# A planned order for the causal attention, and output products of both attentions over full 128 rows instead of half-empty ones

### What is the reference?

```python
h = token_rows(x) + lora_rows(x)
h = h + attn0(layernorm(h))   # rotary, causal
h = h + moe0(layernorm(h))    # 8 experts, the best 2
h = h + attn1(layernorm(h))   # biases, all keys
h = h + moe1(layernorm(h))    # 32 experts, the best 1
# attn0
scores = einsum('bhqd,bhkd->bhqk', q, k) / 4, -inf above the diagonal
out = softmax(scores) @ v            # b h q d
y = out.transpose(0, 2, 1, 3).reshape(B, S, 256) @ Wo.T
# attn1
scores = einsum('bhqd,bhkd->bhqk', Q, K) / 4 + gate * time_bias[clip(k - q)] + is_gate
context = softmax(scores) @ V        # b h q d, transposed (0, 2, 1, 3, 4) with the
y = context.reshape(B, S, 256) @ Wo.T + bo   # batch padded in: rows mix heads and positions
```

### What does the change do?

In both attentions a copy after "norm" moves the 16 channel rows of one half of the data into the idle 16 rows of each head, and the weights are packed to match. In the first attention the halves are two groups of heads; in the second they are positions whose number modulo 4 is 2 or 3. An out job then has half the products. For this the second attention's values product reads `prob` in another order: for one `w`, before, runs of 4 adjacent 32-bit values with 64 bytes from run to run, now single values 64 bytes apart. In the first attention the order of TensorE and VectorE comes from a new class that plays the engines with estimated durations and takes one piece after another, and the copies of the sums move from GpSimd's queue to SyncE's, which waits for each in turn. In the second attention the out jobs come two steps later, and all else of the order and the queues stays.

```diff
@@ -37,15 +37,15 @@
 PARTS_Q = (0, 0, 1, 0, 1, 2)
 PARTS_K = (0, 1, 0, 2, 1, 0)
 PROD = len(PARTS_Q) * HD
-LATEST = (0.75, 0.85)
+LATEST = 0.85


 CG = 32
 V_EXTRA, BAND_EXTRA = 60, 260
 UNITS = 4
 S_SLOTS, PROB_SLOTS = 3, 16
-FOLD_AT, INVERT_AT, STORE_AT, SPREAD_AT = (2, 2), (4, 5), (5, 6), (6, 7)
-NORM_AT, OUT_AT = (8, 8), (8, 9)
+FOLD_AT, INVERT_AT, STORE_AT, SPREAD_AT = 2, 5, 6, 7
+NORM_AT, PACK_AT, OUT_AT = 8, 9, 11
 TURN_LATER = 2
 FIRST_BY = 0.4
 ROW_MAX = 2
@@ -98,6 +98,185 @@
         self.eng.wait_ge(self.sem, self.n)


+class Lanes:
+
+
+    HOP, BACK, FOLD, SPREAD, STORE, PACK = 220, 60, 4000, 7000, 2500, 3000
+    FEED_ACT, FEED_DVE = 600, 1200
+
+    def __init__(self, groups, places, units, s_slots, prob_slots, jobs, width, crossed):
+        self.NG, self.places, self.units, self.jobs = groups, places, units, jobs
+        self.s_slots, self.prob_slots, self.width, self.crossed = s_slots, prob_slots, width, crossed
+        self.NS = len(places) // groups
+        self.order = []
+        self.pe = self.act = self.dve = self.pool = 0
+        self.full, self.done, self.cleared, self.summed = [], [], {}, []
+        self.next_move, self.moved = None, {}
+        self.freed, self.negated, self.turned = [], {}, {}
+        self.maxima = self.turns = self.inverts = self.norms = 0
+        self.inverted, self.normed, self.outs, self.last = {}, {}, [], None
+
+    def pe_time(self, x):
+        kind = x[0]
+        if kind == "score":
+            return max(110, 0.43 * self.width(*x[2:4]))
+        if kind == "pv":
+            return max(250, 1.68 * self.width(*x[2:4]))
+        if kind == "max":
+            qt, j, heads = self.jobs[x[2]]
+            return heads * sum(max(110, 0.43 * min(512, P * (qt + 1) - k)) for k in range(0, P * (qt + 1), 512))
+        return 130 if kind == "turn" else 880
+
+    def dve_time(self, x):
+        if x[0] == "max":
+            qt, j, heads = self.jobs[x[2]]
+            return heads * (78 + 1.042 * P * (qt + 1))
+        return 200 if x[0] == "turn" else 620
+
...
+    def run_sums(self, now):
+
+        while True:
+            g, n = self.inverts, self.norms
+            if g < self.NG and g <= n and (g, 1) in self.moved and self.moved[g, 1] + self.FOLD <= max(self.dve, now):
+                self.dve = max(self.dve, self.moved[g, 1] + self.FOLD) + 400
+                self.inverted[g] = self.dve
+                self.order.append(("invert", g, 0))
+                self.inverts += 1
+            elif (n < g and self.inverted[n] + self.SPREAD <= max(self.dve, now)
+                  and not (n % 2 == 0 and self.outs)):
+                self.dve = max(self.dve, self.inverted[n] + self.SPREAD) + 1150
+                self.normed[n] = self.dve
+                self.order.append(("norm", n, 0))
+                self.norms += 1
+                if n % 2 == 1:
+                    self.outs = [("out", n // 2, i) for i in range(4)]
+            else:
+                return
+
+    def choices(self):
+
+        found, n, p, NJ = [], len(self.full), len(self.summed), len(self.jobs)
+        last = len(self.places) * self.units
+        if n < last:
+            s, u = divmod(n, self.units)
+            g, r, kt = self.places[s]
+            t = self.pe
+            ready = n < self.s_slots or len(self.done) > n - self.s_slots
+            if n >= self.s_slots and ready:
+                t = max(t, self.done[n - self.s_slots] + self.BACK)
+            if s % self.NS == 0 and u == 0:
+                ready = ready and g in self.turned
+                t = max(t, self.turned.get(g, 0) + self.STORE)
+            if ready:
+                found.append((t, ("score", g, r, kt, u)))
+        if p < len(self.places) and len(self.done) >= (p + 1) * self.units:
+            g, r, kt = self.places[p]
+            t = max(self.pe, self.done[(p + 1) * self.units - 1] + self.BACK, self.cleared.get(p, 0) + self.BACK)
+            before = self.places[p - 1][0:2] if kt == 0 and p else None
+            if before in self.moved:
+                t = max(t, self.moved[before] + self.BACK)
+            if before is None or before in self.moved:
+                found.append((t, ("pv", g, r, kt)))
+        begun = self.places[min(n, last - 1) // self.units][0] - (n % (self.NS * self.units) == 0)
+        slot = max(self.pe, self.freed[-2] + self.BACK) if len(self.freed) >= 2 else self.pe
+        g, i = divmod(self.maxima, NJ)
+        more = g < self.NG and g <= begun + 2
+        turn = (max(slot, self.negated[self.turns] + self.BACK), ("turn", self.turns, 0)
+                ) if self.turns in self.negated and self.turns <= begun + 1 else None
+        out = (max(slot, self.normed[2 * self.outs[0][1] + 1] + self.PACK), self.outs[0]) if self.outs else None
+        if turn and turn[0] <= slot:
+            found.append(turn)
+        elif out and (not more or self.last != "out" and out[0] <= self.pe + 100):
+            found.append(out)
+        elif more:
+            found.append((slot, ("max", g, i)))
+        elif turn:
+            found.append(turn)
+        return found
+
+    def rank(self, choice):
+        t, x = choice
+        if x[0] == "score":
+            need = 0 if self.act - self.pe < self.FEED_ACT else 2
+        elif x[0] == "pv":
+            need = 1
+        else:
+            need = -1 if self.dve - self.pe < self.FEED_DVE else 3
+        return round((t - self.pe) / 10), need, t
+
+    def take(self, choice):
+        t, x = choice
+        self.order.append(x)
+        self.pe = t + self.pe_time(x)
+        if x[0] == "score":
+            self.full.append(self.pe)
+        elif x[0] == "pv":
+            self.summed.append(self.pe)
+        else:
+            self.last = x[0]
+            self.dve = max(self.dve, self.pe + self.HOP) + self.dve_time(x)
+            self.freed.append(self.dve)
+            if x[0] == "turn":
+                self.turned[x[1]] = self.dve
+                self.turns += 1
+            elif x[0] == "out":
+                self.dve += 1300 * (x[1] % 2)
+                self.outs.remove(x)
+            else:
+                self.maxima += 1
+                if x[2] == len(self.jobs) - 1:
+                    self.dve += 330
+                    self.negated[x[1]] = self.dve
+
+    def plan(self):
+        total = self.NG * len(self.jobs)
+        while (len(self.summed) < len(self.places) or self.maxima < total or self.turns < self.NG
+               or self.norms < self.NG or self.outs):
+            self.run_act()
+            self.run_sums(self.pe)
+            found = self.choices()
+            if found:
+                self.take(min(found, key=self.rank))
+            elif self.inverts <= self.norms:
+                self.run_sums(self.moved[self.inverts, 1] + self.FOLD)
+            else:
+                self.run_sums(self.inverted[self.norms] + self.SPREAD)
+        return self.order
+
@@ -132,7 +311,7 @@
     t.wqT = [sb(f"wqT{l}", [P, DT, D]) for l in range(2)]
     t.wkT = [sb(f"wkT{l}", [P, DT, D]) for l in range(2)]
     t.wvT = [sb(f"wvT{l}", [P, DT, D]) for l in range(2)]
-    t.woP = [sb(f"woP{l}", [P, HEADS // GH, D]) for l in range(2)]
+    t.woP = [sb(f"woP{l}", [P, 2, D]) for l in range(2)]
     t.bqk = sb("bqk", [P, 2, 2])
     t.bv = sb("bv", [P, D])
     t.bo = sb("bo", [P, D])
...
@@ -222,15 +401,15 @@
                 sp.dma_start(t.bias_strip[:], bass.AP(tensor=strip_dram.tensor, offset=P - 1,
                                                       ap=[[LS - 1, P], [1, STRIP]])).then_inc(strip_in, 16)

-                sp.wait_ge(zeroed, 2)
                 sp.wait_ge(moved, 8)
                 for l in range(2):
                     for gg in range(HEADS // GH):
                         for j in range(GH):

                             d0 = (GH * gg + j) * HD
-                            row, slot = (j, gg) if l == 0 else (gg, j)
-                            sp.dma_start(t.woP[l][32 * row:32 * row + HD, slot, :],
+                            row, low, slot = (j, gg % 2, gg // 2) if l == 0 else (gg, j // 2, j % 2)
+                            at = 32 * row + HD * low
+                            sp.dma_start(t.woP[l][at:at + HD, slot, :],
                                          woT[d0 % P:d0 % P + HD, l, d0 // P, :]).then_inc(placed, 16)
                 sp.wait_ge(near_ready, 1)
                 for s in range(3):
@@ -247,9 +426,6 @@

             @block.gpsimd
             def _(pool):
-                for l in range(2):
-                    pool.memset(t.woP[l][:], 0.0).then_inc(zeroed, 1)
-
                 pool.dma_start(t.key_dram, a["c_key_rows"]).then_inc(key_out, 16)
                 pool.wait_ge(ids_ready, 1)
                 for b in batches:
@@ -799,19 +975,30 @@
         def dve_turn(dve, g, r, bank, aux_free):
             dve.tensor_copy(negmT[:, g % 2, r, :], bank[0:2 * NM, 0:P // 2].bitcast(BF16)).then_inc(aux_free, 1)

-        def fold_sums(pool, g, sem):
-
```

(239 more changed lines are left out.)

16 lines of the change are left out of this document (2 added, 14 removed).

### What did one profiled run look like?

One profiled execution on the slowest core, in us unless ns is written; L12 is line 12 of the kernel. 1 busy time (PEld: TensorE's weight loads), 2 busy tenths in 40 slices (PEclk: granted clock), 3 DMA queues, 4 the chain that ended last, 5 costly groups with the idle time before them and its releaser, 6 DMA issues. The chain is left out here.

```text
span 2887.5 us, 75227 instructions
## 1 busy us (share of the span) xinstructions
PE 2288.2 (79%) x29867; PEld 1516.4 (53%) x29867; DVE 1612.8 (56%) x3766; ACT 1272.9 (44%) x2743; POOL 645.0 (22%) x1060
## 2 busy tenths in 40 slices
PE   4673888888885269999995667999999999983384
PEld 3341344434434269999994332566566665643353
DVE  4595777777753401111113657888777878824743
ACT  0242555555562023333331343666666766760032
POOL 7552233333331711111110000000000000001543
PEclk6786899999996579999997787999999999995587
DMA  4247444444401332342223375242332422205455
GB/s 122 73 146 154 65 69 69 69 69 67 67 21 23 115 108 96 96 154 94 96 93 118 98 219 88 36 73 44 54 59 45 68 47 44 48 15 131 111 165 190
DMA packets 217189, 254.02 MB, mean 88 GB/s; under 512 B 39037, under 2 KB 167373, under 8 KB 216710
## 3 DMA queue, kind: packets, MB, share of 16 engines
q1 hardware_dynamic: 173190, 168.80, 28.3%
q0 software_dynamic: 19776, 44.22, 5.1%
q10 hardware_dynamic: 23872, 36.19, 4.0%
HBM read 276.06 MB, written 87.74 MB: 126 GB/s over the span
## 5 line engine op out<-in xcount | busy, mean ns | idle before, releaser
L1094 ACT ACTIVATE attn_prob<-attn_ps_scores_and_out 128x512 f32<-128x512 f32 (+3 forms) x1792 | 873.7, 556 | 586.7 <-PE attn_ps_scores_and_out L1008 337.4
L788 DVE CUSTOM_DVE_ANT_0 attn_junk<-attn_ps_aux,all_bias_strip 128x1024 bf16<-128x1024 f32 x512 | 610.0, 1222 | 133.2 <-PE attn_ps_aux L769 129.6
L769 PE MATMUL attn_ps_aux<-attn_k_rows,attn_q_rows 96*32 96x512 bf16 (+3 forms) x7168 | 546.1, 374 | 119.6 <-DMA attn_k_rows<-qk_parts 73.4
L1008 PE MATMUL attn_ps_scores_and_out<-attn_q_rows,attn_k_rows 122*32 122x512 bf16 (+4 forms) x7168 | 585.9, 363 | 30.9 <-ACT attn_prob L1094 14.4
L788 DVE CUSTOM_DVE_ANT_0 attn_junk<-attn_ps_aux,attn_mask 128x896 bf16<-128x896 f32 (+7 forms) x512 | 361.4, 752 | 92.6 <-PE attn_ps_aux L769 90.3
L769 PEld LDWEIGHTS attn_ps_aux<-attn_k_rows,attn_q_rows 96*32 96x32 bf16 x7168 | 206.7, 99 | 334.6 <-DVE attn_mx L788 135.5
L1008 PEld LDWEIGHTS attn_ps_scores_and_out<-attn_q_rows,attn_k_rows 122*32 122x32 bf16 (+1 forms) x7168 | 221.5, 97 | 224.6 <-ACT attn_prob L1094 82.1
L1629 ACT ACTIVATE experts_hidden<-experts_ps_hidden,kept_b 128x128 f32<-128x128 f32 x568 | 162.7, 368 | 347.1 <-PE experts_ps_hidden L1582 347.1
L1045 PE MATMUL attn_ps_scores_and_out<-attn_prob,attn_v 128*32 128x256 f32 x4096 | 278.6, 382 | 8.7 <-issue 7.9
L1582 PEld LDWEIGHTS experts_ps_hidden<-experts_xT_tile,experts_w 128*128 128x128 f32 x2272 | 267.5, 194 | 8.1 <-DMA experts_w<-L_ffn_W 4.5
L1582 PE MATMUL experts_ps_hidden<-experts_xT_tile,experts_w 128*128 128x128 f32 x2272 | 267.9, 277 | 4.1 <-DMA experts_w<-L_ffn_W 4.1
(11 more groups left out here) (236 smaller groups left out, 2403.9 us busy)
## 6 DMA issues: line engine op xcount, KB each, us to landing
experts_w<-L_ffn_W ACTq DMA_DIRECT2D x142, 1024.0 KB
qk_parts<-proj_part SPq DMA_DIRECT2D x192, 128.0 KB, 2.4
attn_q_rows<-qk_parts SPq DMA_DIRECT2D x192, 128.0 KB, 4.4
attn_k_rows<-qk_parts SPq DMA_DIRECT2D x192, 128.0 KB, 7.2
v_rows<-proj_v_stage SPq DMA_DIRECT2D x16, 1024.0 KB, 5.2
attn_v<-v_rows SPq DMA_DIRECT2D x32, 512.0 KB, 9.4
combine_y_rows<-y_rows SPq DMA_DIRECT2D x24, 512.0 KB, 8.6
experts_x_tile<-x_rows SPq DMA_DIRECT2D x71, 128.5 KB, 2.1
```

The costliest lines, as they stand in the source:

```text
L769: mm = pe.matmul(cols[c:c + CG, h, k0:k1], qst[g % G][0:PROD, j + h, q:q + CG], kst[g % G][0:PROD, j + h, k0:k1], start=True, stop=True)
L788: ins = dve.tensor_tensor_reduce(junk[:, n % 4, h * w:(h + 1) * w], cols[:, h, 0:w], added, 1.0, NEG, ALU.add, ALU.max, mx[:, g % 2, c + h ...
L1008: mm = pe.matmul(bank[c:c + CG], kst[g % G][0:KS, j, kt * P + c:kt * P + c + CG], qst[g % G][0:KS, j, q0:q1], start=True, stop=True)
L1094: act.activation(prob[:, n % PROB_SLOTS, at:512], psS[:, n % S_SLOTS, at:512], ACT.Exp).then_inc(probs_ready, 1)
```

### How long did it take before?

| | before |
|---|---|
| time, median of 3 runs | 2882.76 us (2880.83 to 2883.08) |
| the profiled execution's own time, its span | 2889.28 us, 2887.5 us |
| busy: TensorE (PE), its weight load (PEld) | 2288.2 us, 1516.4 us |
| busy: VectorE (DVE), ScalarE (ACT), GpSimd (POOL) | 1612.8, 1272.9, 645.0 us |
| first attention (300 to 900 us): PE busy, granted clock | 499.48 of 600 us, 0.95 |
| second attention (1850 to 2550 us): PE busy, granted clock | 678.22 of 700 us, 0.99 |

### What happened to the run time?

New time over old: 1.0283, so slower.

The changed kernel takes 2963.22 us (median of 4, 2959.44 to 2973.38) against 2882.92 us of the kernel before in the same comparison: ratio 1.0283, 95% interval 1.0254 to 1.0311, so some 80 us slower. The two attentions went opposite ways.

A forecast was written before the change was run, and what follows sets the result against it. The prediction took TensorE to bound the second attention (busy 678.22 of 700 us) and to be busiest, but not full, in the first. Its terms, 34 + 27 + 20 - 6 = 75 us less, gave 2808 us, range 2755 to 2900.

The forecast's parts named there:

- the strongest way to a slower kernel: Second attention's values product slowed by single 32-bit values 64 bytes apart: about 2934 us; slower by over 0.2% given 0.21.
- half as long again: Second attention's values product, busy for 251.4 us, slowed by single-value reads: 126 us on top.
- The output products of the first attention: First attention: out products busy for 69.0 us are halved, so 34 us go.
- The order of the first attention: First attention: new order takes back 20 us of the 66 us of waits before max and out products.
- The fear that VectorE would meet the copies of the sums late: First attention: sums' copies stand behind value loads in SyncE's queue; a reason to count only 20 of 66 us.
- The output products of the second attention: Second attention: halving takes 31 us off, 27 counted because part lay beside other products.
- the last packing copy: End of each attention: the last packing copy adds some 3 us, 6 in all.
- The sum without the read order: Whole kernel: 34 + 27 + 20 - 6 = 75 us less, with nothing charged for the new read order.

### Why was the prediction wrong?

**The main cause.** The kernel became 2.83% slower because the values product of the second attention now reads each 32-bit value of the exponentials 64 bytes from the one before, instead of in runs of four adjacent values. Its record went from 382 to 604 ns, its busy time from 278.6 to 494.0 us, in a stage in which TensorE had been busy for 678.22 of 700 us. With the old order alone put back into the changed kernel it took 2796.39 us, ratio 0.9657 to the kernel before; with the new order alone put into the kernel before it took 3070.12 us, ratio 1.0619. Taken out or put in, the order is worth 176 to 181 us, more than everything else in the change gave.

**The step that failed.** The prediction named this product as the strongest way to a slower kernel, and then set it aside: a 32-bit product of 256 columns takes 382 ns in one record and a 16-bit product of twice the columns 339, so there seemed to be time left for each value. That compares durations of single records, and says neither how fast records follow each other nor how long a value takes that stands alone. Four values products run side by side, each into 32 of the 128 output rows, and their records start in sets of four. In the kernel before, a set starts 215 ns after the set ahead of it (median of adjacent sets), long before the 382 ns of that one have passed: 0.84 ns for each of 256 values. A set of bf16 max products starts some 219 ns after the one ahead: 0.43 ns for each of 512. So a 32-bit value did have more time than a bf16 one, but not enough: in the changed kernel a set starts 430 ns after the one ahead, 1.68 ns a value, exactly half the rate. With pieces of two adjacent values it is 217 ns.

When only one of the four products side by side read single values, its own records took 609 ns and came every 430, its neighbours' stayed at 379 and 215, and the kernel was as slow (ratio 1.0651) as with all four (1.0619). In each stretch of the values product the neighbours got 0.71 us ahead (median), and by the next one the lead was down to 0.07. So the pace of the stage was that of the slowest of the four; what made the others wait for it was not tried.

**The size given to that way.** It was priced as "half as long again", 126 us on top. The record is 58% longer, but busy time grew by 77%, from 278.6 / 1024 = 0.27 us to 0.48 us a set, and the distance from set to set by 100%. Since the sets overlap, a record's duration is a poor measure of the rate. The order costs some 177 us of the 215 us of added busy time; some of the rest was idle time in the stage before (in 700 us, 22 us without any product before and 4 after).

**The output products of the first attention** were to give back their 34 us of busy time. Made twice again, as many as before, they cost only 20.7 us, by one trace that can be off by some 5: some of them lie in time that TensorE waits anyway.

**The order of the first attention** was counted at 20 us and is worth more. The attention ends 80 us earlier (last output product at 816.7 us, before at 896.5), and 59 us remain with the output products doubled (the same code differed by up to 9 us from trace to trace). The fear that VectorE would meet the copies of the sums late, behind the value loads in SyncE's queue, did not come true on balance. Two waits of the changed kernel, from 300 to 900 us (engine and line waited for, us in total, times, the longest):

```profile
DVE attn_sums_folded L1333 <- DMA attn_sums_folded<-attn_oT: 49.9, 10, 15.8
...
DVE attn_junk L964 <- PE attn_ps_aux L945: 35.7, 64, 1.4
```

VectorE does wait 49.9 us for folded sums, 15.8 at the longest, but before the change it had waited 58.8 us for them, 11.6 at the longest; its waits for the max products fell from 76.9 to 35.7 us. TensorE's idle time ahead of max products went from 32.4 to 24.5 us, ahead of output products from 33.8 to 19.2, ahead of scores from 20.2 to 10.0 and ahead of the values product from 11.2 to 4.7. How the 59 us divide between the planned order and the queue was not tried apart.

**The output products of the second attention** were counted at 27 us, less 3 for the last packing copy. With the old read order in the changed kernel the stage is 16.0 us shorter than before, and with pieces of two values 20.5, though the products' busy time fell by 29 us (64.2 to 35.1). The end of the stage did not gain from packing: TensorE waited 11.4 us for the last "norm", and now waits 15.1 us for the last packing copy.

**What this leaves.** The sum without the read order was too careful: 75 us forecast, 80 + 16 = 96 us measured. That its total would have been near the truth is in part luck, since a first attention that gave 80 us instead of 51 stood against a second that gave 16 instead of 24, each with its packing copy counted. Had the read order been free, as the forecast took it to be, the kernel would have come to 0.9657 x 2882.92 = 2784 us.

**Reading it from the profile.** The page before could not show the price, because no product with moving data in single values ran in it. It had one hint: in the second attention the output products loaded 32-bit weights four values apart in 136 ns, in the first attention adjacent ones in 110 ns. With adjacent values the second attention's load, too, took 110 ns. What could be read there was the distance from set to set, 215 ns, which is what the new order then doubled. The Trainium skill, page SBUF — State Buffer, section Door 1: The DMA port swizzle, says that consecutive accesses need at least two hits in a 16-byte line to run at full bandwidth. The runs agree with it: with pieces of two adjacent values the record took 381 ns and the kernel's ratio was 0.9657, the same as with pieces of four, and with single values it took 604 ns. The page gives no size for the penalty; the size is this case's: 215 ns more from set to set, 0.84 ns for each of 256 values. Single values at another distance than 64 bytes were not tried as moving data.

### What carries over to other kernels?

When an access pattern changes, treat an instruction whose time may depend on it as a term of the sum, not as a remark beside it, above all in a stage whose engine is 97% busy: a record's average duration is no evidence of slack, and the distance from the start of one set of products to the next is the number to compare. If a layout must be split for a later copy, split it so that two adjacent 32-bit values stay together in what TensorE reads: that kept the packed halves and gave a ratio of 0.9657 instead of 1.0283. Where products run side by side, one slow one is enough: the kernel was as slow with one of four as with all.

### What had not been expected of the hardware

- Moving data of 32 bits, 256 columns, 64 bytes from piece to piece: 604 ns a record with one value to a piece, 381 with two, 382 with four; from set to set 430, 217 and 215 ns. It is a step and not a slope, and a factor of two in rate.
- Four such products side by side: with one, two or four of them reading single values the group is busy for 504.5, 504.5 and 492.6 us, against 278.6 with none, though the records of the neighbours stay at 379 ns. With one or two of four this busy time overlaps the neighbours' next work, so it can't be added to that of other groups.
- Loading 32 columns of 32-bit weights took 136 ns with values 16 bytes apart, and 110 ns both with adjacent values and with values 8 bytes apart, as in the run with pieces of two. This load, too, is at full speed with two values in 16 bytes and not with one.
